# Attention scores from two fp32r parts in two row halves of the array, in place of three bf16 parts

## The chip, the cores and the metric

One Trainium2 chip; the kernel runs as one program on all 8 cores. Two cores share a batch element: each gets the whole 1024 tokens of the element and gives back 512 of them. The metric is the device time in microseconds (us) of the slowest core. The engines are called as in the profile: PE (TensorE matmul), PEld (its weight load), DVE (VectorE), ACT (ScalarE), POOL (GpSimd), SP (SyncE, which issues the DMAs).

## The reference

Two layers over x of shape (4, 1024, 256), float32; each is a layer norm and then the sum of x, an attention part and a feed-forward part. The change is in layer 1's attention.

```python
xn = _layernorm(x)
x = x + L0_attn(xn) + L0_ffn(xn)      # layer 0: cumulative pooling, and weights from a 16 entry table
xn = _layernorm(x)
# layer 1 attention, 16 heads of 16 features
qkv = einsum('bsd,ed->bse', xn, w_qkv) + b_qkv        # -> q, k, v per head
scores = einsum('bhqd,bhkd->bhqk', q, k) / sqrt(16)
probs = softmax(scores); out = einsum('bhqk,bhkd->bhqd', probs, v)
attn = einsum('bsd,ed->bse', out, w_o) + b_o
# layer 1 feed-forward: 8 routed experts, top 2 of them, and a shared one, silu(h g) * (h u) @ down
x = x + attn + (routed + shared)
```

## The kernel before

**Precision.** Matmul operands are split into parts, so that products keep float32's accuracy. Most matmuls use two fp32r parts (hi and lo) and three products (`split3`, L53 to L55). The attention scores use three bf16 parts of q and of k, made at the start of layer 1 and laid under each other in the rows of one operand, so that one matmul of 6 x 16 = 96 rows sums the six products that matter. `SLOTS` says which part of q meets which part of k in each 16 rows.

**Making the parts.** For each of the six blocks in `QK` (four of k, two of q, each 128 features by 512 tokens) PE makes the projection (`query_key`), ACT rounds it to bf16 (`first_part`, L1428), DVE takes the rest (`rest_of`, L1570), ACT rounds the rest (`second_part`, L1433) and POOL takes the third (`third_part`, L1074). SP stores the parts to HBM (`store_parts`, L1014) and loads them back with the head in its place (`load`, L1019), 12 DMAs for each of the four groups of four heads: `k_stack[g]` and `q_stack[g]` hold the four heads of a group side by side, in the same 96 rows.

**The maximum.** Softmax subtracts each query's maximum. The maxima are found by a first pass of the same matmuls with queries as output rows (`first_maximum`, L1189, for the first 38 blocks; `max_block`, L1267, for the other 90), which DVE reduces (L1564, L1654). Their negatives are split into three parts by POOL (`split_maxima`, L1099 to L1107), turned by PE (`turned_maxima`, L1249), copied by ACT (`m_rows`, L1521 and L1465) and put by one DMA (`turn_maxima`, L1035) into three more rows of `q_stack`; against them stand rows of ones in `k_stack`, which POOL writes by a memset of rows 96 to 127 (L1117). So the score matmul (`score_block`, L1259) of 99 rows gives scores less the maximum, which ACT exponentiates (L1453) into `probs`.

**Order.** Each engine's order is written out by hand; engines meet at semaphores. After layer 0 the stages are:
- A: normalisation of the tokens on DVE (`normalise`, L1678, first and second half), transposes on PE (L1142), q, k and v, the router. The router's weights come from a chain of small DVE operations (L1620 to L1643); PE needs them at L1346.
- B: the experts' chunks (`gate_and_up`, `down_chunk`, L1234 to L1238). One chunk takes 12 matmuls of 512 and 12 of 256 columns, and four first maxima are put between them, each by itself, all through PSUM bank 5.
- C and D: attention, 4 groups x 8 steps of 128 keys. In a step PE makes four scores of the next step and (C) four maxima of a later group in turn, and then the weighted values of this step (`weighted_values`, L1277: four heads in four groups of 32 columns of the array). Scores go round PSUM banks 0 to 2 and maxima round banks 3 to 5; a score waits for the exponential three scores back, a maximum for the reduction three maxima back. Steps of D have no maxima left to make; four of them take a piece of the last chunk (L53 to L55) instead.

POOL's and DVE's part at the start of layer 1 stands in this order: POOL takes low parts of weights (L1053, L1062), then the memsets of `v_sb`, `zeros` and `k_stack`, then third parts; DVE normalises, takes low parts, rests and values.

## Time and profile before

| | |
|---|---|
| runs | 391.5 and 407.33 us, median 399.41 |
| the profiled execution | 391.03 us; cores' spans 384.7 to 388.7 us, slowest core 5 |
| busy on the slowest core | PE 84%, DVE 74%, PEld 55%, ACT 51%, POOL 36% |
| chain of waits that ended last, by engine | PE 41%, DVE 11%, ACT 2% of the span |
| granted TensorE clock | 1.00 in every 10 us from 220 us on; 0.60 in 170 to 180, 0.67 in 180 to 190, 0.88 in 190 to 200 |
| stage A | 170 to 217 us |
| stage B, 11 chunks with weights of the router | 217 to 284 us |
| stage C, 21 steps with maxima | 284 to 346 us, 2.85 us a step |
| stage D, 11 steps | 346 to 378 us, 2.40 us a step at its fastest |
| SP's queue | issues nothing from 176.5 to 195.7 us |

How to read the profile: the granted clock is that of TensorE as a share of 2.4 GHz, so 0.50 is 1.2 GHz. A matmul's time in a row runs from its start to its modelled end; matmuls are pipelined, so what one costs in a stream is the distance between two starts. An idle time in brackets is the engine's wait before the row, with what ended it. Where a row has x4, it merges four instructions, and its time is that of all of them.

### The profile page before, as it was taken

How to read it: one execution, taken by the hardware profiler on the slowest of the kernel's cores; microseconds unless marked ns; L12 is line 12 of the kernel's file. 1: busy time of each engine (PE TensorE's matmuls, PEld its weight loads, DVE VectorE, ACT ScalarE, POOL GpSimd, SP SyncE). 2: the span in 40 equal slices, each digit the busy share in tenths (PEclk: the TensorE clock that was granted, in tenths of full speed). 3: DMA queues.
4: the chain of work that ended last, by engine and by line, in shares of the span. 5: the costliest groups of instructions: out<-in, count | busy, mean ns of one | idle time of the engine just before them, and what ended most of it. 6: DMA issues, size and time to landing. Idle time of an engine off the chain costs nothing.

```text
span 387.5 us, 4919 instructions; the slowest of 8 cores (384.7 to 388.7 us)
## 1 busy us (share of the span) xinstructions
PE 326.6 (84%) x1691; PEld 214.5 (55%) x1691; DVE 287.9 (74%) x429; ACT 199.0 (51%) x360; POOL 139.2 (36%) x134
## 2 busy tenths in 40 slices
PE   0499879987787989945898789989899999998975
PEld 0277547765676867933896667767632333322215
DVE  6999899869979598589748586777789888860004
ACT  4067966661343512322556334343477767777681
POOL 8300073077536362328556558665501001010000
PEclk9999989999999898986699899999999999999999
DMA  6890000096000000016045999000000000000001
GB/s 153 219 303 27 1 0 0 6 261 188 2 0 2 2 0 0 2 17 197 3 162 159 153 150 138 2 0 2 1 2 2 1 2 1 3 0 3 0 0 54
DMA packets 20977, 21.45 MB, mean 55 GB/s; under 512 B 3274, under 2 KB 18394, under 8 KB 20954
## 3 DMA queue, kind: packets, MB, share of 16 engines
q1 hardware_dynamic: 20954, 21.15, 23.0%
q8 instruction: 13, 0.21, 0.2%
q14 instruction: 10, 0.08, 0.1%
HBM read 18.21 MB, written 2.88 MB: 54 GB/s over the span
## 4 chain that ended last, share of the span: by engine, by line
PE 41%; DVE 11%; ACT 2%; issue 1%; DMA 1%; ACTq 0%
PE ps L1277 8%; PE ps L1259 7%; PE ps L1267 5%; DVE parts L1678 3%; PE ps L53 3%; PE ps L54 3%; PE ps L55 3%; PE ps L1189 2%; PE ps L1234 2%; PE ps L1238 2%; PE ps L1236 2%; ACT parts L1453 2%; DVE half_max L1564 1%; PE ps L1175 1%; PE ps L1177 1%
## 5 line engine op out<-in xcount | busy, mean ns | idle before, releaser
L1453 ACT ACTIVATE parts<-ps 128x512 f32<-128x512 f32 x128 | 65.8, 602 | 23.1 <-PE ps L1259 23.1
L356 PE MATMUL ps<-mask,table 128*128 128x464 f32 (+2 forms) x144 | 46.1, 448 | 19.6 <-DVE mask L632 19.1
L1654 DVE TENSOR_REDUCE half_max<-ps 128x1 f32<-128x512 f32 x90 | 56.0, 683 | 8.1 <-PE ps L1267 7.9
L632 DVE TENSOR_SCALAR mask<-region,entry 128x928 fp32r<-128x928 int32 (+2 forms) x72 | 54.4, 817 | 2.1 <-PE ps L356 2.0
L1259 PE MATMUL ps<-q_stack,k_stack 99*128 99x512 bf16 x128 | 45.3, 382 | 4.5 <-ACT parts L1453 3.2
L356 PEld LDWEIGHTS ps<-mask,table 128*128 128x128 f32 x144 | 27.1, 212 | 33.5 <-DVE mask L632 19.5
L1564 DVE TENSOR_REDUCE half_max<-ps 128x1 f32<-128x512 f32 x38 | 26.1, 687 | 12.0 <-PE ps L1189 12.0
L1277 PE MATMUL ps<-parts,v_sb 128*32 128x512 f32 x256 | 34.1, 605 | 0.1
L1267 PE MATMUL ps<-k_stack,q_stack 96*128 96x512 bf16 x90 | 33.7, 380 | 0.4 <-DVE half_max L1654 0.4
L1259 PEld LDWEIGHTS ps<-q_stack,k_stack 99*128 99x128 bf16 x128 | 11.7, 97 | 39.1 <-ACT parts L1453 24.7
L53 PE MATMUL ps<-xt_hi,gu_hi 128*128 128x512 f32 (+2 forms) x56 | 27.9, 498 | 1.3 <-DVE qkv L1585 1.3
L668 DVE RECIPROCAL stage<-stage 128x512 f32<-128x512 f32 x8 | 26.7, 3344 | 0.0
L301 POOL TENSOR_TENSOR hid_lo<-hid,hid_hi 116x512 fp32r<-116x512 f32 (+1 forms) x12 | 16.3, 1361 | 25.0 <-ACT hid_hi L558 25.0
L1661 DVE RECIPROCAL inv<-ps 128x16 f32<-128x16 f32 x4 | 1.0, 258 | 30.8 <-PE ps L1286 30.8
L1099 POOL TENSOR_TENSOR m_parts<-neg_max,zeros 128x16 bf16<-128x16 f32 x4 | 0.9, 220 | 63.6 <-DVE neg_max L1650 63.6
L53 PE MATMUL ps<-xt_hi,f_hi 128*116 128x512 f32 (+1 forms) x48 | 19.3, 402 | 4.8 <-DVE hid L649 4.8
L54 PE MATMUL ps<-xt_hi,gu_lo 128*128 128x512 f32 (+2 forms) x56 | 22.1, 395 | 0.0
L55 PE MATMUL ps<-xt_lo,gu_hi 128*128 128x512 f32 (+2 forms) x56 | 21.9, 391 | 0.0
L1080 POOL TENSOR_TENSOR hid_parts<-qkv,hid_parts 128x512 fp32r<-128x512 f32 (+1 forms) x13 | 17.2, 1324 | 13.0 <-ACT hid_parts L1446 13.0
L296 POOL TENSOR_TENSOR w_lo<-stage,w_hi 128x512 fp32r<-128x512 f32 x5 | 7.3, 1486 | 37.2 <-ACT w_hi L586 34.4
L1419 ACT ACTIVATE dn_hi<-dn 128x256 fp32r<-128x256 f32 (+2 forms) x14 | 5.8, 413 | 27.3 <-PE ps L1238 27.3
L552 ACT ACTIVATE hid<-ps 116x512 f32<-116x512 f32 (+1 forms) x12 | 7.1, 596 | 23.6 <-PE ps L55 15.0
(234 smaller groups left out, 835.9 us busy)
## 6 DMA issues: line engine op xcount, KB each, us to landing
k_stack<-k_parts SPq DMA_DIRECT2D x24, 128.0 KB, 6.3
region<-in_idx SPq DMA_DIRECT2D x5, 464.0 KB, 9.6
region<-in_idx SPq DMA_DIRECT2D x3, 512.0 KB, 10.8
k_parts<-parts SPq DMA_DIRECT2D x4, 384.0 KB, 2.6
q_stack<-q_parts SPq DMA_DIRECT2D x24, 64.0 KB, 6.8
region<-in_gate_w SPq DMA_DIRECT2D x2, 704.0 KB, 7.7
region<-in_up_w SPq DMA_DIRECT2D x2, 704.0 KB, 7.0
dn<-in_down_w SPq DMA_DIRECT2D x1, 1408.0 KB, 9.6
```

The costliest lines, as they stand in the source:

```text
L53: pe.matmul(out, w_hi, x_hi, start=first, stop=False, skip_group_check=True)
L54: pe.matmul(out, w_lo, x_hi, start=False, stop=False, skip_group_check=True)
L55: return pe.matmul(out, w_hi, x_lo, start=False, stop=last, skip_group_check=True)
L356: ins = pe.matmul(ps[:, (2 * i + h) % LOOK_BANKS, 0:cols], table[:, pair, :], mask[:, n % MASKS, h, 0:cols], start=(pair == 0), stop=(pair ...
L632: dve.tensor_scalar(mask[:, n % MASKS, :, 0:cols], idx[:, :, lo:lo + cols], entry[:, pair:pair + 1], None, ALU.is_equal).then_inc(mask_ok, 1)
L668: dve.reciprocal(sums[:, u, :], sums[:, u, :]).then_inc(recip_ok, 1)
L1259: pe.matmul(ps[:, n % 3, :], k_stack[hg][0:ROWS + PART, j, s * P:(s + 1) * P], q_stack[hg][0:ROWS + PART, j, :], start=True, stop=True).th ...
L1267: pe.matmul(ps[:, max_bank(g, u), :], q_stack[g][0:ROWS, j, qt * P:(qt + 1) * P], k_stack[g][0:ROWS, j, kh * BLK:(kh + 1) * BLK], start=Tr ...
L1277: ins = pe.matmul(o_ps[32 * j:32 * j + VW, :], v_sb[:, s, h, :], probs[:, s % 2, j, :], start=(s == 0), stop=(s == KT - 1))
L1453: act.activation(probs[:, s % 2, j, :], ps[:, (HG * t + j) % 3, :], ACT.Exp, scale=1.0 / HD ** 0.5).then_inc(exp_ok, 1)
L1564: dve.tensor_reduce(half_max[:, u // HU, u % HU:u % HU + 1], misc, AX.X, ALU.max, negate=True).then_inc(first_reduced, 1)
L1654: dve.tensor_reduce(half_max[:, g % 2, u:u + 1], ps[:, max_bank(g, u), :], AX.X, ALU.max, negate=True).then_inc(reduced, 1)
```

## The change

- q and k are split into two fp32r parts; `SLOTS` has three pairs (hi hi, lo hi, hi lo), so a head takes 48 rows. Heads 0 and 1 of a group lie in rows 0 to 47, heads 2 and 3 in rows 64 to 111 (`head_rows`), and a matmul of a head uses the row half of the array in which it lies.
- `second_part` and `third_part` are gone: ACT makes the high part (`high_part`), DVE the low (`low_part`). `parts` has five slots for six blocks, so the last one waits for the first store.
- The maxima are split in two by two POOL operations in place of five, and turned in float32. Two DMAs, one for each part, put them into rows 48 and 49 and 112 and 113.
- The ones are written to these rows of `k_stack` by eight DMAs on SP, ahead of the stores, from a row that layer 0 left in `spare`. The memset is gone.
- Loads: again 12 DMAs for each group, 3 slots x 2 halves for each of q and k.
- The order of heads: scores go 0, 2, 1, 3 (`TURN_ORDER`), maxima begin with heads 2 and 3 (`unit`), and in odd turns the maximum stands ahead of the score, so that neighbours lie in different halves.

```diff
-ROWS = 6 * HD
-SLOTS = ((0, 0), (1, 0), (2, 0), (0, 1), (1, 1), (0, 2))
+SPLIT = 2
+ROWS = 3 * HD
+TILE = P // 2
+HT = HG // 2
+SLOTS = ((0, 0), (1, 0), (0, 1))
+LOADS = 2 * 2 * len(SLOTS)
+TURN_ORDER = (0, 2, 1, 3)
+PART_SLOTS = 5
...
+def head_rows(j, n=ROWS):
+
+    return slice(j // HT * TILE, j // HT * TILE + n)
...
-    return u // (2 * QT), u // 2 % QT, u % 2
+    v = u // 2
+    return (1 - u % 2) * HT + v // (2 * QT), v // 2 % QT, v % 2
...
+        for g in range(NHG):
+            for half in range(2):
+                row = half * TILE + ROWS
+                sp.dma_start(k_stack[g][row:row + SPLIT, :, :].bitcast(F32).rearrange("p h (n t) -> p (h n) t", t=BLK),
+                             ones_row.rearrange("p (o t) -> p o t", o=1).broadcast_to([SPLIT, HT * NB, BLK])
+                             ).then_inc(ones_in, 16)
...
-            sp.dma_start(q_stack[g][ROWS:ROWS + PART, :, :], m_rows[:]).then_inc(m_in, 16)
+            for r in range(SPLIT):
+                sp.dma_start(q_stack[g][ROWS + r::TILE, :, :].bitcast(F32),
+                             m_rows[r * HG:(r + 1) * HG, :].bitcast(F32)).then_inc(m_in, 16)
...
-        def third_part(i):
-            wait(pool, part2, i + 1)
-            pool.tensor_tensor(parts[:, i, 2, :], rest[:, i % 2, :], parts[:, i, 1, :],
-                               ALU.subtract).then_inc(part3, 1)
...
-            pool.wait_ge(in_split, h * 4 + 1)
...
+            pool.wait_ge(in_split, h + 1)
+            pool.tensor_tensor(m_parts[:, 1, :], neg_max[:], m_parts[:, 0, :], ALU.subtract).then_inc(split_ok, 1)
...
-        for g in range(NHG):
-            pool.memset(k_stack[g][ROWS:P, :, :].bitcast(F32), TWO_ONES).then_inc(ones_ok, 1)
-            pool.wait_ge(ones_ok, g + 1)
...
-            pe.matmul(misc, q_stack[g][0:ROWS, j, q * P:(q + 1) * P], k_stack[g][0:ROWS, j, kh * BLK:(kh + 1) * BLK],
+            rows = head_rows(j)
+            pe.matmul(misc, q_stack[g][rows, j % HT, q * P:(q + 1) * P], k_stack[g][rows, j % HT, kh * BLK:(kh + 1) * BLK],
...
                 for j in range(HG):
+
+                    if units and j % 2:
+                        max_block(*units[j])
                     if s < STEPS - 1:
                         score_block(hg, s + 1, j)
                     elif hg < NHG - 1:
                         score_block(hg + 1, 0, j)
-                    if units:
+                    if units and j % 2 == 0:
                         max_block(*units[j])
...
-        def second_part(i):
-            wait(act, rest_ok, i + 1)
-            act.activation(parts[:, i, 1, :], rest[:, i % 2, :], ACT.Copy).then_inc(part2, 1)
+            if i >= PART_SLOTS:
+                wait(act, parts_out[i - PART_SLOTS], 16)
+            act.activation(parts[:, i % PART_SLOTS, 0, :], ps[:, QK_BANK[i], :], ACT.Identity,
+                           bias=qk_bias[:, c:c + 1]).then_inc(part_hi, 1)
...
-        def rest_of(i):
+        def low_part(i):
             c = QK[i][1]
-            wait(dve, part1, i + 1)
-            wait(dve, part3, i - 1)
-            dve.scalar_tensor_tensor(rest[:, i % 2, :], ps[:, QK_BANK[i], :], qk_bias[:, c:c + 1], parts[:, i, 0, :],
-                                     ALU.add, ALU.subtract).then_inc(rest_ok, 1)
+            wait(dve, part_hi, i + 1)
+            dve.scalar_tensor_tensor(parts[:, i % PART_SLOTS, 1, :], ps[:, QK_BANK[i], :], qk_bias[:, c:c + 1],
+                                     parts[:, i % PART_SLOTS, 0, :].bitcast(F32), ALU.add, ALU.subtract).then_inc(part_lo, 1)
```

POOL at the start of layer 1, before (L1112 to L1114 set `v_sb` and `zeros`, L1069 is `down_low`, L1062 `gate_up_low`, L1080 `hidden_low`):

```order
L1114 MEMSET zeros 128x16
L1117 MEMSET k_stack 32x2048 x4
L1074 TENSOR_TENSOR parts<-region,parts 128x512 x2
L1069 TENSOR_TENSOR dn_lo<-dn,dn_hi 120x256
L1074 TENSOR_TENSOR parts<-region,parts 128x512 x2
L1069 TENSOR_TENSOR dn_lo<-dn,dn_hi 120x256
L1074 TENSOR_TENSOR parts<-region,parts 128x512 x2
L1062 TENSOR_TENSOR gu_lo<-region,gu_hi 128x512
```

and the same place now, with its new line numbers (L1097 is `down_low`, L1090 `gate_up_low`, L1103 `hidden_low`):

```order
L1131 MEMSET zeros 128x16
L1097 TENSOR_TENSOR dn_lo<-dn,dn_hi 120x256 x2
L1090 TENSOR_TENSOR gu_lo<-region,gu_hi 128x512
L1103 TENSOR_TENSOR hid_parts<-qkv,hid_parts 120x512
L1097 TENSOR_TENSOR dn_lo<-dn,dn_hi 128x256
```

The four memsets and the six third parts are gone, and nothing stands in their place on POOL.

PE in one step of stage C, group 0's scores and group 1's maxima, before (L1277 is `weighted_values`, L1259 `score_block`, L1267 `max_block`):

```order
L1277 MATMUL ps1<-parts,v_sb 32x512 x4
L1259 MATMUL ps1<-q_stack0,k_stack0 128x512
L1267 MATMUL ps1<-k_stack1,q_stack1 128x512
L1259 MATMUL ps1<-q_stack0,k_stack0 128x512
L1267 MATMUL ps1<-k_stack1,q_stack1 128x512
L1259 MATMUL ps1<-q_stack0,k_stack0 128x512
L1267 MATMUL ps1<-k_stack1,q_stack1 128x512
L1259 MATMUL ps1<-q_stack0,k_stack0 128x512
L1267 MATMUL ps1<-k_stack1,q_stack1 128x512
```

and now (L1292, L1273, L1282 are the same three):

```order
L1292 MATMUL ps1<-parts,v_sb 32x512 x4
L1273 MATMUL ps1<-q_stack0,k_stack0 128x512
L1282 MATMUL ps1<-k_stack1,q_stack1 128x512 x2
L1273 MATMUL ps1<-q_stack0,k_stack0 128x512 x2
L1282 MATMUL ps1<-k_stack1,q_stack1 128x512 x2
L1273 MATMUL ps1<-q_stack0,k_stack0 128x512
```

The second and the fourth maximum stand ahead of their score now, so that the last matmul ahead of the weighted values is a score and no longer a maximum; eight matmuls there are as before.

## Rows read from the trace of the kernel before

**Rows 1.** The page, chain of waits that ended last: share of the span by line.
```profile
PE ps L1277 8%; PE ps L1259 7%; PE ps L1267 5%; DVE parts L1678 3%; PE ps L53 3%; PE ps L54 3%; PE ps L55 3%; PE ps L1189 2%; PE ps L1234 2%; PE ps L1238 2%; PE ps L1236 2%; ACT parts L1453 2%; DVE half_max L1564 1%; PE ps L1175 1%; PE ps L1177 1%
```

**Rows 2.** Line L1678 (shortest/median/longest in ns), and DVE's timeline: start us, us, instruction.
```profile
L1678 DVE TENSOR_SCALAR parts<-x_sb,rstd,shift x8: 407/1403/3202, 170.1 to 184.6; 128x256 f32<-128x256 f32 x8
...
182.66 3.86 DVE L1678 TENSOR_SCALAR parts<-x_sb,rstd,shift 128x256 f32<-128x256 f32 x2
```

**Rows 3.** Timelines of POOL and of SP's queue.
```profile
182.66 7.46 POOL L1117 MEMSET k_stack<- 32x2048 f32 x4
...
205.59 2.29 POOL L1074 TENSOR_TENSOR parts<-region,parts 128x512 bf16<-128x512 f32 x2 [5.20 <-ACT parts L1433]
...
223.56 2.69 SPq L1019 DMA_DIRECT2D k_stack<-k_parts  x6
```

**Rows 4.** PE's timeline; stretches of 1 us: PE, PEld, DVE, ACT, POOL busy, granted clock, DMA.
```profile
186.58 1.97 PE L1142 MATMUL ps<-ident,parts 128*128 128x128 f32 x8 [4.20 <-DVE parts L1678]
...
187.00:188.00 1.00, 1.00 (x7) 1.00 (x6) 0.00 (x0) 0.27 (x1) 1.00 (x1) 0.50 0.00 0
192.00:193.00 1.00, 1.00 (x8) 1.00 (x8) 1.00 (x3) 0.42 (x1) 0.00 (x0) 0.75 0.00 0
```

**Rows 5.** Timelines of DVE (router's chain) and PE.
```profile
206.12 0.68 DVE L1622 TENSOR_TENSOR score<-score,total 128x32 f32<-128x32 f32 x1
206.83 1.07 DVE L1624 TENSOR_TENSOR group<-score 128x16 f32<-128x16 f32 x1
...
210.99 0.19 DVE L1629 TENSOR_TENSOR kept_score<-score,g_rank 128x32 f32<-128x32 f32 x1
...
216.35 0.66 PE L1346 MATMUL ps<-ident_b,w_parts 128*96 128x128 bf16 x4 [2.31 <-DVE w_parts L1643]
```

**Rows 6.** PE's timeline in stage B.
```profile
228.91 0.39 PE L1189 MATMUL ps<-k_stack,q_stack 96*128 96x512 bf16 x1 [1.64 <-DVE half_max L1564]
...
230.19 0.39 PE L1189 MATMUL ps<-k_stack,q_stack 96*128 96x512 bf16 x1
...
235.55 0.39 PE L1189 MATMUL ps<-k_stack,q_stack 96*128 96x512 bf16 x1
```

**Rows 7.** PE's timeline in stage C, one step.
```profile
314.42 0.38 PE L1267 MATMUL ps<-k_stack,q_stack 96*128 96x512 bf16 x1
...
315.73 0.38 PE L1267 MATMUL ps<-k_stack,q_stack 96*128 96x512 bf16 x1
...
316.04 1.06 PE L1277 MATMUL ps<-parts,v_sb 128*32 128x512 f32 x8
...
317.04 0.39 PE L1259 MATMUL ps<-q_stack,k_stack 99*128 99x512 bf16 x1
...
317.27 0.38 PE L1267 MATMUL ps<-k_stack,q_stack 96*128 96x512 bf16 x1
```

**Rows 8.** DVE's timeline in the same step.
```profile
314.84 2.48 DVE L1654 TENSOR_REDUCE half_max<-ps 128x1 f32<-128x512 f32 x4 [0.23 <-PE ps L1267]
```

**Rows 9.** PE and PEld in stage D: values, turned maxima; transposes' end and fp32r matmuls.
```profile
347.93 1.07 PE L1277 MATMUL ps<-parts,v_sb 128*32 128x512 f32 x8
348.83 0.38 PE L1249 MATMUL ps<-ident_b,m_parts 128*12 128x128 bf16 x4
...
357.66 0.18 PEld L53 LDWEIGHTS ps<-xt_hi,gu_hi 128*112 128x112 f32 x1
357.77 0.18 PEld L54 LDWEIGHTS ps<-xt_hi,gu_lo 128*112 128x112 f32 x1
...
357.69 0.48 PE L53 MATMUL ps<-xt_hi,gu_hi 128*112 128x512 f32 x1
358.00 0.40 PE L54 MATMUL ps<-xt_hi,gu_lo 128*112 128x512 f32 x1
358.24 0.40 PE L55 MATMUL ps<-xt_lo,gu_hi 128*112 128x512 f32 x1
```

**Rows 10.** PE's timeline at the head of group 3.
```profile
352.30 0.81 PE L1259 MATMUL ps<-q_stack,k_stack 99*128 99x512 bf16 x3 [0.55 <-DMA q_stack<-m_rows]
```

155 lines of the change are left out of this document (74 added, 81 removed).

## The prediction

> **What bounds the kernel now.** I began with the spans of the cores, in the table above: they lie within 4 us, so I read the slowest, core 5. The profiled execution took 391.03 us; the runs of before are 391.5 and 407.33, so this execution stands at the lower of them and 2% below their median of 399.41. All sums are against 391.0. (A difference of about 2%, 8 us, is what a measurement of this kernel can tell from no change.)
>
> The chain of waits says what sets the end: by the table PE for 41% of the span, and DVE for 11%. By line [rows 1] PE's part is in many small pieces, and DVE's largest, 3%, is L1678, the normalisation of the tokens at the start of layer 1. So PE's pieces have to be read stage by stage, and that line by itself.
>
> Stage A, start of layer 1, 170 to 217 us. DVE's L1678 takes 0.41 us at best and 3.2 at worst [rows 2]. Its last two take 3.86 us together, from 182.66 on; at the same 182.66 POOL begins its four memsets of k_stack, 7.46 us or 1.87 each, two of which end with the two DVE operations [rows 2, 3]. So DVE is held while POOL works in SBUF. PE waits 4.20 us for the block, then runs at the lower clock (granted 0.50) until about 192.5 [rows 4]. Later the router's chain on DVE sets when PE gets the weights; PE waits 2.31 us for it [rows 5].
>
> Stage B, expert chunks, 217 to 284 us. PE is busy without a gap but for a few waits for DVE; the same place of the loop comes back after 5.36 us (230.19, 235.55), four of its matmuls being first maxima [rows 6].
>
> Stage C, attention with maxima, 284 to 346 us. A step takes 2.85 us on PE and returns to the same place: M0 at 314.42, M3 at 315.73, the weighted values at 316.04, S0 at 317.04, M0 at 317.27 (S a score matmul, M a maximum) [rows 7]. DVE has 2.48 us of reductions in a step, then idles [rows 8]. But DVE is in PE's ring: M3 waits for the reduction of M0. 0.42 us after M0 starts, the reduction begins (314.84); it takes 0.68; the 1.31 us from M0 to M3 are this wait as much as six matmuls of 0.22. So PE's work here can't be halved for a gain of its size.
>
> Stage D, 346 to 378 us, no maxima: a step is exp 0, S3, values, S0, exp 0 again.
>
> **The change, part by part.**
>
> 1. POOL's memsets of k_stack go (7.46 us), replaced by eight DMAs on SP, whose queue is empty from 176.5 to 195.7 us (table above); at 0.45 us each (six of its DMAs take 2.69 us [rows 3]) they need 3.6 us and are hidden. If they were late, the stores behind them would be; there are 15 us of room. The last two normalisations then take about 0.41 us: from 182.66 they end near 183.5, not 186.5. **-3.1 us**; ends 0 (the four are held by something else) and -3.1.
>
> 2. PE's wait before the second transposes falls from 4.20 to about 1.1 us. On this core the clock is back at half when the wait ends, and rises in the slice from 192 [rows 4]. At the full clock the 5.9 us up to 192.5 would take half: -2.9. Other cores have the low stretch elsewhere, and the slowest counts. **-2.0**; ends 0 and -2.9.
>
> 3. Six third parts leave POOL, six second parts leave ACT. Two third parts lie at 205.59 to 207.88 and hold two router operations on DVE to 0.68 and 1.07 us, where one of the same shape takes 0.19 [rows 3, 5]. That is 0.49 + 0.88 = 1.37 us on the path to L1346. **-1.3**; ends 0 and -1.4. ACT's six copies lie beside PE work: nothing. Stores carry 512 KB for 384, loads the same bytes in pieces twice as large, issued some 2 us earlier: nothing, with PE needing the first stack only at 223 and finding it without a wait.
>
> 4. The 38 first maxima become matmuls of 48 rows in one row half, each alone between matmuls of the full array. No row-half matmul is in this trace; the nearest is the change to the column parts and back. Into them: 0.31 us from M3 to the values where the spacing is 0.22, +0.09. Out of them: 1.00 to S0, but 0.90 to L1249, which is in column parts too, +0.10 [rows 7, 9]. In neither case is the next load done ahead (PEld's row begins with the matmul's), and an fp32r load that is not ahead costs 0.08 more: L53 to L54 0.31, L54 to L55 0.24 [rows 9]. Two changes of mode and two bare loads: 0.09 + 0.10 + 0.16 = 0.35 us. Times 38 is 13.3; a few are hidden in the waits for DVE (1.64 us at 228.9 [rows 6]), so I take 0.30: **+11.4**; ends 0 and +13.3. I take it near the upper end since the column parts are the only row there is. The Trainium skill, "TensorEngine Tiling (Array Packing)", Key Properties, says that changing the tiling mode, and not just the tile, drains TensorE; by this rule the sum stays as it is, and if only its other statement there held, that tiles work independently, this term would be 0 and the sum +0.6.
>
> 5. Stage C: 21 steps. Loads of 128 columns follow each other by 0.11 us in fp32r (357.66, 357.77) [rows 9]. Column parts do overlap (eight matmuls of 512 in 1.00 us, 0.125 each), so I assume that row halves do, paced by their loads. New loop: M0 to M3 1.31 + 0.08 (load of M3 after its wait) = 1.39; M3 now stands ahead of S3, not behind it, +0.11; to the values 0.31; 1.00; S0 and M0 0.22. Sum 3.03 for 2.85: **+3.8**. Ends: loads of one half wholly beside the other 1.31 + 0.01 + 0.31 + 1.00 + 0.10 = 2.73, -2.5; no overlap at all 1.39 + 0.23 + 0.31 + 1.00 + 0.34 = 3.27, +8.8.
>
> 6. Stage D: 7 steps with two bare fp32r loads, 0.16 each, and 4 in which L53 to L55 stand between values and S0, one change of mode more, about 0.28. **+2.2**; ends 0 and +2.5.
>
> 7. The maxima's rows go by two DMAs in place of one, the second issued 0.45 us later. PE waited for that DMA (0.55 us at 352.30 [rows 10]) at the heads of three groups: up to 1.4. POOL's split is 0.9 us shorter, but PE takes it in its own order. **+1.0**; ends 0 and +1.4.
>
> Sum: -3.1 - 2.0 - 1.3 + 11.4 + 3.8 + 2.2 + 1.0 = **+12.0**, 403 us.
>
> **Rivals.**
> - **R1, a row half costs no change of mode.** Term 4 is 0: 391.6 us, no change. For it: the 96-row maxima among 128-row matmuls cost their plain 0.23 us. Against it: the column parts.
> - **R2, the other side: faster.** The mode is free and the idle half loads while the other streams, so that stage C goes down to 2.73 us a step, bounded by the reduction of M0 and not by loads; the clock holds in stage A. -3.1 - 2.9 - 1.4 - 2.5 + 0.5 = -9.4: 381.6 us. The 0.5 is what is left of terms 6 and 7. It decides from 0.04 us or less of cost per first maximum, since 38 x 0.04 is 1.5 and 383 is the bound. For it: stage A's gain rests on rows; against it: bare loads have to vanish after waits.
> - **R3, halves don't overlap** and modes cost: term 5 is +8.8, 408 us. For it: two matmuls never overlapped in full-array rows. If the halves neither overlap nor cost a change, it is 396.6.
> - **R4, the clock falls** to its lower level in attention: the values (1.00 us) and two matmuls of 0.22 double, 1.44 x 32 steps = 46 us more than the forecast, 449 us. Against it: the granted clock is 1.00 in every stretch there (table above).
>
> **How the numbers follow.** Chances: forecast 0.44, R1 0.27, R2 0.13, R3 0.13, R4 0.03. The forecast's own range is 396 to 408 (term 4 half gone; terms 2 and 5 at their ends). The range over the cases, leaving out half of R2 and R4 and the edge of R3, is 384 to 411. Faster than 383 us: most of R2, 0.13 with a sliver of R1. Within 2%: R1, the rest of R2, a fifth of the forecast: 0.35. Slower than 399: 0.52.
>
> **What would show it.** Step 1: the last two L1678 at 0.4 us, PE's wait under 1.5. Step 2: clock 1.00 through the second transposes. Step 3: the router's two operations near 0.2 us. Step 4: the loop of stage B at 5.36 + 4 x 0.3 = 6.6 us; 5.4 would be R1. Step 5: the step at 3.03 us (2.73: R2; 3.27: R3), and a score and a maximum starting 0.11 us apart. Step 6: steps of 2.56 us where 2.40 stood. The forecast is wrong above all if the matmul behind a lone row-half one starts 0.23 us after it.
>
> The Trainium skill, "SBUF — State Buffer", on the shared pair of ports, says that DVE and GpSimd hold it exclusively, the loser blocking for the whole instruction. By this rule the normalisations end with the POOL operations, and the trace agrees (3.86 us for two beside memsets, 0.41 for one at best); without it, term 1 would be 0 and the sum +15.1.

## The result, and the profile after

The changed kernel takes 406.46 us (median of 12 runs, 403.4 to 429.61), the kernel before in the same sitting 399.53 us (median of 10). The ratio is **1.0399, with a 95% interval of 1.0367 to 1.0432: slower by 4%**. The medians differ by less, 1.7%, because they take in disturbed runs, which the ratio leaves out. The profiled execution took 403.4 us, 12.4 more than the 391.03 of before; the forecast for it was 403.0. So the sum fits one execution, and is still too small: 12.0 on 391.0 is 3.1%, and the ratio says 3.7 to 4.3%, some 15.6 us. Below it will turn out that the near hit is luck: it is made of one term with the wrong sign and one effect without a term.

The spans of the cores are the first thing to read. They no longer lie within 4 us:

```profile
core: us from the first to the last instruction, mean granted TensorE clock
...
core 3: 401.6 us, clock 0.945
core 4: 401.3 us, clock 0.940
...
core 6: 393.0 us, clock 0.965
core 7: 392.4 us, clock 0.965
```

Six cores need 399.6 to 401.6 us and two need 392.4 and 393.0. The chain of waits of the slowest core by line, beside [rows 1]: score (L1273) and maximum (L1282) matmuls weigh less, and DVE's reduction of maxima (L1665) has come in.

```profile
PE ps L1292 7%; PE ps L1273 4%; DVE half_max L1665 4%; PE ps L53 4%; PE ps L1202 4%; PE ps L55 3%; PE ps L54 3%; PE ps L1282 3%; DVE parts L1689 2%; PE ps L1247 2%; PE ps L1249 2%; PE ps L1251 2%; DMA q_stack<-qkv_hi 1%; ACT parts L1469 1%; PE ps L1301 1%
```

**Stage A gained what was expected.** First DVE's timeline on core 5 of the kernel before (start us, us, instruction), then DVE's and PE's on core 3 of the changed one, with the idle time before a row in brackets; they answer [rows 2, 4, 5]:

```profile
178.17 8.36 DVE L1678 TENSOR_SCALAR parts<-x_sb,rstd,shift 128x256 f32<-128x256 f32 x4
```

```profile
177.12 5.21 DVE L1689 TENSOR_SCALAR parts<-x_sb,rstd,shift 128x256 f32<-128x256 f32 x4
182.38 1.09 PE L1154 MATMUL ps<-ident,parts 128*128 128x128 f32 x8 [1.07 <-DVE parts L1689]
...
200.78 0.19 DVE L1632 TENSOR_TENSOR score<-score,total 128x32 f32<-128x32 f32 x1
201.00 0.17 DVE L1634 TENSOR_TENSOR group<-score 128x16 f32<-128x16 f32 x1
...
209.23 0.42 PE L1361 MATMUL ps<-ident_b,w_parts 128*96 128x128 bf16 x4 [2.02 <-DVE w_parts L1653]
```

Four normalisations take 5.21 us for 8.36 (the last two 0.39 and 0.40 us for 1.97 each), PE's wait is 1.07 for 4.20, and its eight transposes take 1.09 us for 1.97, which is the full clock for the lower one; the router's two operations 0.19 and 0.17 for 0.68 and 1.07. PE reaches the router's transposes at 209.23, where the slowest core before reached them at 216.35.

**Stage B lost it.** PE on core 7, which answers [rows 6]; L1202 is the first maximum, the other lines are products of the whole array:

```profile
219.16 0.50 PE L1202 MATMUL ps<-k_stack,q_stack 48*128 48x512 f32 x1
...
222.27 0.50 PE L1202 MATMUL ps<-k_stack,q_stack 48*128 48x512 f32 x1
222.70 0.50 PE L53 MATMUL ps<-xt_hi,gu_hi 128*128 128x512 f32 x1
...
225.96 0.49 PE L1202 MATMUL ps<-k_stack,q_stack 48*128 48x512 f32 x1
```

From 219.16 to 225.96 the loop comes back after 6.80 us, for 5.36. The product behind a first maximum starts 0.43 us after it, where full-array products follow each other by 0.23.

**Stage C is quicker, not slower.** One step on core 7, which answers [rows 7]:

```profile
289.10 0.49 PE L1282 MATMUL ps<-k_stack,q_stack 48*128 48x512 f32 x1 [0.35 <-DVE half_max L1665]
289.11 0.49 PE L1273 MATMUL ps<-q_stack,k_stack 50*128 50x512 f32 x1
289.53 1.06 PE L1292 MATMUL ps<-parts,v_sb 128*32 128x512 f32 x8
290.52 0.49 PE L1273 MATMUL ps<-q_stack,k_stack 50*128 50x512 f32 x1
290.53 0.73 PE L1282 MATMUL ps<-k_stack,q_stack 48*128 48x512 f32 x2
...
291.84 0.50 PE L1282 MATMUL ps<-k_stack,q_stack 48*128 48x512 f32 x1 [0.34 <-DVE half_max L1665]
```

M3 and S3, in different halves, start 0.01 us apart, each with its own load (PEld's rows begin with them), and the step takes 2.74 us (289.10 to 291.84) for 2.85. PE now stands 0.35 us a step for DVE's reduction.

**Stage D.** First the kernel before on core 7, then the changed kernel, a plain step of each: ScalarE's row says how long it waited for the score that the matmul below it gives.

```profile
367.54 2.06 ACT L1453 ACTIVATE parts<-ps 128x512 f32<-128x512 f32 x4 [0.33 <-PE ps L1259]
...
368.19 0.10 PEld L1259 LDWEIGHTS ps<-q_stack,k_stack 99*128 99x128 bf16 x1 [0.75 <-ACT parts L1453]
368.19 0.39 PE L1259 MATMUL ps<-q_stack,k_stack 99*128 99x512 bf16 x1 [0.26 <-ACT parts L1453]
```

```profile
372.86 2.07 ACT L1469 ACTIVATE parts<-ps 128x512 f32<-128x512 f32 x4 [0.54 <-PE ps L1273]
373.51 0.18 PEld L1273 LDWEIGHTS ps<-q_stack,k_stack 50*128 50x128 f32 x1 [0.89 <-ACT parts L1469]
373.51 0.50 PE L1273 MATMUL ps<-q_stack,k_stack 50*128 50x512 f32 x1 [0.45 <-ACT parts L1469]
```

The exponentials take 2.06 and 2.07 us; ScalarE's idle time between the steps goes from 0.33 to 0.54, and so the step from 2.40 to 2.61.

**And the clock falls**, which it did not before. Stretches of core 3 and of core 7: busy us of PE, PEld, DVE, ACT, POOL, then the granted clock.

```profile
290.00:297.00 7.00, 7.00 (x30) 2.22 (x30) 4.25 (x8) 3.53 (x8) 0.00 (x0) 0.53 0.01 2
...
358.60:369.00 10.40, 9.69 (x32) 3.49 (x31) 0.68 (x2) 4.69 (x10) 0.00 (x0) 0.51 0.01 2
```

```profile
290.00:297.00 7.00, 6.30 (x46) 2.22 (x38) 6.24 (x11) 4.98 (x10) 0.00 (x0) 1.00 0.01 4
...
358.60:369.00 10.40, 9.03 (x46) 3.16 (x45) 0.68 (x2) 6.20 (x12) 0.00 (x0) 1.00 0.00 0
```

On core 3 PE is granted its lower level of 1.2 GHz for almost all of both stretches and does 62 matmuls there; core 7, at 2.4 GHz, does 92. Cores 0 to 5 have such stretches. Cores 6 and 7 have none up to the last two steps of D; on core 7 the clock is then at 0.50 from 376.2 to 379.6 us.

Each low stretch of stage C begins within 0.6 us of the first values matmul, and each of stage D 7.5 to 8.8 us behind the first one of D. On core 3 PE was busy for 5.23 of the 7 us ahead of the first values, where the kernel before has 5.83 on core 7; in the first 8 us of D the two are close, 6.50 and 6.63. So what differs ahead of the fall in D is hardly the time in which PE works.

The books, in us, from the start of the router's transposes, the first values matmul, and the same matmul 20 and 30 steps on; core 7 is a core without a low stretch but for the end of the last of these steps, and the last column sets the slowest cores (3 against 5) side by side:

| part | core 7 | slowest cores |
|---|---|---|
| to the router's transposes (A) | 214.69 to 206.11: -8.6 | -7.1 |
| to the first values (B) | 68.67 to 80.68: +12.0 | +10.5 |
| 20 steps of C | 58.95 to 58.42: -0.5 | +1.7 |
| 10 steps of D | 28.60 to 31.56: +3.0 | +6.4 |
| the rest | +1.2 | +1.4 |
| span | 385.3 to 392.4: +7.1 | 388.7 to 401.6: +12.9 |

In C and D the slowest core has 1.7 - (-0.5) + 6.4 - 3.0 = 5.6 us more than core 7; that is its low clock. The 1.2 and 1.4 us of the rest are a low clock too: cores 2 and 5, whose clock is at 1.00 there until the very end, need 14.4 us for it as before. And the -0.5 of C is made of two parts: 14 plain steps gain some 0.11 us each, 1.5 in all, and the six steps around its two changes of group lose 1.0.

### The profile page after: what moved, and what is told of

The parts are those of the page before. It is cut to its first block, busy times and chain, and to the rows that moved or that the text cites. A ratio compares the mean times of both kernels' runs of the same rounds, so it can differ in the third digit from the quotient of the medians.

```text
span 401.6 us, 4906 instructions; the slowest of 8 cores (392.4 to 401.6 us)
## 1 busy us (share of the span) xinstructions
PE 337.8 (84%) x1691; PEld 220.0 (55%) x1691; DVE 282.6 (70%) x429; ACT 196.0 (49%) x354; POOL 122.3 (30%) x112
## 4 chain that ended last, share of the span: by engine, by line
PE 40%; DVE 12%; ACT 2%; DMA 1%; issue 1%; SPq 0%; DVEq 0%; ACTq 0%
PE ps L1292 7%; PE ps L1273 4%; DVE half_max L1665 4%; PE ps L53 4%; PE ps L1202 4%; PE ps L55 3%; PE ps L54 3%; PE ps L1282 3%; DVE parts L1689 2%; PE ps L1247 2%; PE ps L1249 2%; PE ps L1251 2%; DMA q_stack<-qkv_hi 1%; ACT parts L1469 1%; PE ps L1301 1%
## 5 line engine op out<-in xcount | busy, mean ns | idle before, releaser
L1665 DVE TENSOR_REDUCE half_max<-ps 128x1 f32<-128x512 f32 x90 | 56.0, 682 | 10.4 <-PE ps L1282 10.4
L1273 PE MATMUL ps<-q_stack,k_stack 50*128 50x512 f32 x128 | 47.0, 482 | 6.9 <-ACT parts L1469 4.8
L1273 PEld LDWEIGHTS ps<-q_stack,k_stack 50*128 50x128 f32 x128 | 20.8, 198 | 36.2 <-ACT parts L1469 23.9
L1282 PE MATMUL ps<-k_stack,q_stack 48*128 48x512 f32 x90 | 34.1, 468 | 7.2 <-DVE half_max L1665 7.2
L1292 PE MATMUL ps<-parts,v_sb 128*32 128x512 f32 x256 | 37.2, 655 | 0.0
L53 PE MATMUL ps<-xt_hi,gu_hi 128*128 128x512 f32 (+2 forms) x56 | 26.5, 474 | 0.0
L1282 PEld LDWEIGHTS ps<-k_stack,q_stack 48*128 48x128 f32 x90 | 15.2, 194 | 17.3 <-DVE half_max L1665 17.0
L53 PE MATMUL ps<-xt_hi,f_hi 128*116 128x512 f32 (+1 forms) x48 | 19.2, 400 | 4.8 <-DVE hid L649 4.8
L1103 POOL TENSOR_TENSOR hid_parts<-qkv,hid_parts 128x512 fp32r<-128x512 f32 (+1 forms) x13 | 17.0, 1306 | 18.6 <-ACT hid_parts L1462 18.6
L1122 POOL TENSOR_TENSOR m_parts<-neg_max,zeros 128x16 fp32r<-128x16 f32 x4 | 0.9, 220 | 67.5 <-DVE neg_max L1660 67.5
L1090 POOL TENSOR_TENSOR gu_lo<-region,gu_hi 128x512 fp32r<-128x512 f32 (+2 forms) x14 | 17.8, 1274 | 11.6 <-ACT gu_hi L1431 11.6
```

The lines of the kernel that those rows point to most:

```text
L53: pe.matmul(out, w_hi, x_hi, start=first, stop=False, skip_group_check=True)
L1273: pe.matmul(ps[:, n % 3, :], k_stack[hg][rows, j % HT, s * P:(s + 1) * P], q_stack[hg][rows, j % HT, :], start=True, stop=True).then_inc(s ...
L1282: pe.matmul(ps[:, max_bank(g, u), :], q_stack[g][rows, j % HT, qt * P:(qt + 1) * P], k_stack[g][rows, j % HT, kh * BLK:(kh + 1) * BLK], st ...
L1292: ins = pe.matmul(o_ps[32 * j:32 * j + VW, :], v_sb[:, s, h, :], probs[:, s % 2, j, :], start=(s == 0), stop=(s == KT - 1))
L1665: dve.tensor_reduce(half_max[:, g % 2, c:c + 1], ps[:, max_bank(g, u), :], AX.X, ALU.max, negate=True).then_inc(reduced, 1)
```

## The experiments

Theory A: the price in stage B is the array's change of shape around a lone row-half product. Its rivals: fp32r itself, or the new order. For the clock there were three: theory 1, that two halves side by side leave PE less time in work; theory 2, that half of the array's rows in use is enough, whatever the time; theory 3, the same as a share of rows, time with 48 of them not counting in full. Kernels of one sitting share the runs of the kernel before. The runs fell on more than one chip; where two ratios come from different sittings I say so and go by the steps within the traces. In the sittings of runs 3, 5 and 7 to 13, two to eight cores of each profiled execution are granted a clock of 0.81 from 86 to 246 us, with spells of 0.50 in it, ahead of stage C (in run 7 two cores from 188 to 347 us), and the kernel before takes some 399 us there, at a mean clock of 0.89 to 0.90 on most of its cores, for 393 us at 0.94 to 0.95 in the sitting of runs 1, 2, 4 and 6. So that stretch is not the change's doing.

**1. First maxima over the whole array.**
```
-pe.matmul(misc, q_stack[g][rows, ...], k_stack[g][rows, ...], ...)
+pe.matmul(misc, xt_hi[:, OWN, 0, (u % QT) * P:(u % QT + 1) * P], xt_hi[:, OWN, 1, :], ...)
```


> The changed kernel, with one edit: each first maximum (the score product of the first group of heads, one in every 5 or so matmuls of the loop in which the layer's router, expert and projection work runs, stage B) is a full-array fp32r product of other data that already lies in SBUF, 128 rows by 128 columns of weights against the same 512 moving columns. The maxima of the first group are therefore not those of its scores; nothing else is left out. Theory A (the price of the change in stage B is the row half: each lone 48-row fp32r matmul between full-array ones costs two switches of the array's shape and two weight loads that nothing covers, 0.36 us): loop of stage B back from 6.80 us to 5.3 to 5.5, 38 x 0.36 = 13.7 us less, time 0.965 to 0.98 of the changed kernel's, that is 1.00 to 1.01 of the kernel before. Theory B (the price is fp32r itself, or the new order in which two products of different heads alternate, not the row half): loop stays at 6.5 or more, time 1.035 to 1.045 of the kernel before. The stretches of lower granted clock in stages C and D, if they come from these stages' own matmuls, stay, and with them some 8 us.

Measured: 1.0073 [1.0049, 1.0098] of the kernel before, for 1.0399 in another sitting. PE in stage B, core 7; the two are one loop apart, with three other first maxima between them:

```profile
221.90 0.40 PE L1202 MATMUL ps<-xt_hi 128*128 128x512 f32 x1
...
227.45 0.40 PE L1202 MATMUL ps<-xt_hi 128*128 128x512 f32 x1
```

5.55 us, for 5.36 before and 6.80 with row halves: 0.05 each is fp32r, 0.31 is the row half. Theory A holds. The low clock stayed in C, on all eight cores, and in D seven cores fall, for 7 to 20 us, where in the changed kernel it is six for 10 to 14.

**2. The kernel before with first maxima of 48 rows.**
```
-q_stack[g][0:ROWS, ...], k_stack[g][0:ROWS, ...]
+q_stack[g][0:ROWS // 2, ...], k_stack[g][0:ROWS // 2, ...]
```


> The kernel before, with one edit: each first maximum takes rows 0 to 47 of its two stacks in place of 0 to 95 (bf16, half of its products left out, so the maxima of the first group of heads are not exact). Nothing else differs. Theory A1 (the switch of the array's shape and the uncovered weight load cost whatever the type): loop of stage B 5.36 -> 6.3 to 6.8 us, 0.25 to 0.36 per first maximum, time +9 to +14 us, ratio 1.025 to 1.035. Theory A2 (the load of bf16 weights is quick, some 0.03 us against the 0.11 that an fp32r load takes uncovered, so most of the 0.36 is fp32r): 0.1 to 0.2 each, +4 to +8 us, 1.01 to 1.02. Theory B (a row half costs nothing by itself): within 1 us, 1.00.

Measured: 1.0196 [1.0168, 1.0223], +7.7 us. Core 7, one loop:

```profile
229.36 0.39 PE L1189 MATMUL ps<-k_stack,q_stack 48*128 48x512 bf16 x1
...
235.74 0.39 PE L1189 MATMUL ps<-k_stack,q_stack 48*128 48x512 bf16 x1
```

6.38 us: 0.26 for each, with bf16. The loop is in A1's range, the time in A2's: 38 x 0.26 is 9.9, of which the waits for DVE in stage B hide some. So most of the 0.36 is the row half whatever the type, and 48 rows cost more here than 96.

**3. Each first maximum twice.**
```
+pe.matmul(misc, q_stack[g][rows, ...], k_stack[g][rows, ...], start=True, stop=True)
 pe.matmul(misc, q_stack[g][rows, ...], k_stack[g][rows, ...], ...).then_inc(first_ps, 1)
```


> The changed kernel with each first maximum issued twice in a row, both in the same row half, to the same bank with the same result. If the switches of the shape make up the price: the second one costs its stream alone, 0.21 us, and the loop of stage B goes from 6.80 to 7.65 us (4 in a loop). If each row-half product pays for its own load besides: 0.32 us each, loop 8.1. If a row half is slow in itself (0.36 more each): loop 9.1.

Core 6, one loop, each pair being L1202 and L1204:

```profile
224.56 0.49 PE L1202 MATMUL ps<-k_stack,q_stack 48*128 48x512 f32 x1
224.89 0.39 PE L1204 MATMUL ps<-k_stack,q_stack 48*128 48x512 f32 x1
...
232.30 0.49 PE L1202 MATMUL ps<-k_stack,q_stack 48*128 48x512 f32 x1
```

7.74 us, 0.94 more for four, 0.23 each: a second row-half product costs what any product costs. So 0.36 is paid once for going into the row half and back, not for each product in it.

**4. The kernel before with the ones by DMA alone.**
```
-for g in range(NHG):
-    pool.memset(k_stack[g][ROWS:P, :, :].bitcast(F32), TWO_ONES).then_inc(ones_ok, 1)
-    pool.wait_ge(ones_ok, g + 1)
+pool.memset(ones_row[:], TWO_ONES).then_inc(ones_ok, 1)
...
+for g in range(NHG):
+    sp.dma_start(k_stack[g][ROWS:ROWS + PART, :, :]..., ones_row....broadcast_to(...)).then_inc(ones_in, 16)
```


> The kernel before with the part of the change in stage A alone: the rows of ones below each k_stack come by DMA from a small row in SBUF (3 partitions by 256 words, set once by GpSimd), in place of four memsets over 32 partitions by 4096 words on GpSimd. Third parts stay on GpSimd and bf16 scores stay. All is computed. Theory A (GpSimd's memsets slow VectorE's tensor_tensor beside them and hold up the chain to the first expert matmul): VectorE's second four subtractions 8.36 -> 5.2 us each, transposes of the router's weights 3 us earlier or more, time -3 to -6 us, ratio 0.985 to 0.993. Rival (what freed VectorE was that GpSimd had no third parts to do): -1 us or nothing, 0.997 to 1.00. Rival with the other sign (the DMAs from one row, 2 KB descriptors to 3 partitions, stand in SP's queue ahead of the stores of the parts and delay the loads of the stacks): first maxima begin with a DMA wait, +1 to +3 us.

(The memsets that go are 32x2048 words each, as [rows 3] has them; the 4096 is their count in bf16, and a piece of the DMAs is 1 KB.) Measured: **0.9862 [0.9844, 0.9880]**, 5.4 us faster than the kernel before. Core 7:

```profile
177.68 5.28 DVE L1682 TENSOR_SCALAR parts<-x_sb,rstd,shift 128x256 f32<-128x256 f32 x4
...
201.41 0.69 DVE L1626 TENSOR_TENSOR score<-score,total 128x32 f32<-128x32 f32 x1
202.13 1.07 DVE L1628 TENSOR_TENSOR group<-score 128x16 f32<-128x16 f32 x1
```

The normalisations have their whole gain and the router's two operations, beside third parts on POOL, have none. That parts terms 1 and 2 from term 3 by a run: the mean start of the router's transposes over the eight cores is 214.5 us before, 210.1 here and 208.0 in the changed kernel, so 4.4 us belong to the memsets and 2.1 to the third parts. Stage A is the same in other kernels too, which shows how far this holds: 215.5 in run 2, whose stage A is that of the kernel before, and 209.2 and 208.7 in runs 1 and 6, which have that of the changed one. So the memsets' part is 4.4 to 5.4 us, the third parts' 0.9 to 2.1. This kernel is faster than both: the change's one good part needs nothing of the rest.

**5. The memsets put back into the changed kernel**, on columns of v_sb.
```
+for n in range(4):
+    pool.memset(v_sb[P - 32:P, :, :, HD + 1:VW], 0.0).then_inc(fill_ok, 1)
+    pool.wait_ge(fill_ok, n + 1)
```


> The changed kernel with four memsets of 32 partitions on GpSimd (32x1920 words each, to columns of v_sb that it has just set to the same zeros) at the place where the kernel before had the four of k_stack. All is computed. Together with the kernel before with ones by DMA it splits the gain of stage A. If the memsets are the cause of VectorE's slow subtractions: L1689's second four 5.2 -> 8.4 us, TensorE reaches the transposes of the router's weights some 4 us later, time +3 to +5 us, 1.008 to 1.013 of the changed kernel's. If the missing third parts were the cause: less than 1 us.

Measured: 1.0437 [1.0412, 1.0462] of before, in another sitting than the changed kernel's two (1.0399 and 1.0345), which is too loose for 3 us. Within the trace, core 2:

```profile
177.79 6.51 DVE L1693 TENSOR_SCALAR parts<-x_sb,rstd,shift 128x256 f32<-128x256 f32 x4
182.43 5.27 POOL L1135 MEMSET v_sb<- 32x1920 f32 x3
```

6.51 us, not the 8.4 that I had expected: the memsets began at 182.43, when only the last normalisation was still to come. The mean start of the router's transposes on cores 0 to 3 is 210.4 for 208.5. The direction is that of run 4, the size about half.

**6. Everything over the whole array.** As in 1, and for scores and maxima too.
```
-pe.matmul(ps[:, n % 3, :], k_stack[hg][rows, ...], q_stack[hg][rows, ...], ...)
+pe.matmul(ps[:, n % 3, :], xt_hi[:, OWN, 0, turn * P:(turn + 1) * P], xt_hi[:, OWN, 1, :], ...)
```


> The changed kernel with every score, every maximum and every first maximum as a full-array fp32r product of other data of the same 128 columns of weights and 512 moving columns, in the new order. The attention's numbers are not those of its scores; all other work, the loads and stores of the stacks too, stays. Theory A (row halves: two products of different halves run side by side, which takes 0.2 us a step from TensorE, so it stands idle longer and the granted clock falls to the lower level in stages C and D): stage C's step 2.74 -> 2.9 to 3.0 us (TensorE's columns as before), stage D's plain step 2.61 -> 2.4, no stretch at granted clock 0.5 after 220 us on any core; stage B as in the run with full first maxima alone. Time 0.98 to 0.99 of the run with full first maxima, 0.99 to 1.00 of the kernel before. Theory B (the lower clock comes from something else that the change brought: the longer waits for VectorE, ScalarE or the second DMA of maxima): stretches at 0.5 of some 7 and 10 us stay on cores 0 to 5, time 1.01 of the kernel before.

Measured: 1.0057 [1.0037, 1.0078]. Theory A had the clock right and both steps wrong. A step of stage C is 3.17 us, not 2.9 to 3.0: fp32r at full width costs 0.32 a step over bf16, and the halves had taken off 0.43. A plain step of D is 2.61, not 2.4, exactly as with halves. So D's loss is fp32r in one place, the score that ScalarE waits for, which has nothing to cover it: PEld's row there went from 0.10 to 0.18 us and PE's from 0.39 to 0.50. In the four steps with L53 the row halves do cost: 3.30 here for 3.51. The clock stays at 1.00 in C and D on all cores (core 3's 0.96 in D is the tail).

**7. All scores and maxima in one row half**, so that no two overlap.
```
-rows = head_rows(j, ROWS + SPLIT)
+rows = head_rows(j % HT, ROWS + SPLIT)
```


> The changed kernel, but in stages C and D every score and every maximum reads the lower row half of the stacks (the heads of the upper half take the data of the lower, so the attention of half of the heads is not theirs). Type, rows (48 and 50), order and shape of every product stay; what goes is that two neighbours can run side by side. First maxima stay as in the changed kernel. Theory 1 (two halves at once take time from TensorE, it stands idle more, and the granted clock falls for that): stage C step 2.74 -> 3.1 to 3.2 us as in the run with full products, no stretch at 0.50 in stages C and D, time within 1 per cent of the changed kernel's either way. Theory 2 (half of the array's rows in use, whether side by side or not, lets the clock fall): step 3.1 to 3.2 us and the stretches at 0.50 stay and are as long or longer, time 1.02 to 1.04 of the changed kernel's. If the two halves do not overlap after all, the step stays at 2.74.

Measured: 1.1256 [1.1229, 1.1283] of the kernel before, some 8% above the changed kernel of other sittings: far outside theory 1's one per cent and beyond theory 2's four. The step at full clock is 3.17 us, as theory 1 and 2 both said, so overlap is worth the 0.43 by itself. But cores 2, 3 and 6 run at 0.50 for 34 to 78 us of stage C, with steps of 5.57 us. (On cores 2 and 3 the clock is 0.81 ahead of and behind the 0.50.) Theory 1, that the overlap is to blame, falls: here nothing overlaps, PE is busier, and although only three cores fall in C, for six in the changed kernel, they stay low for 34 to 78 us, for 3 to 7.

**8 and 9. The whole-array kernel of run 6 with 72 and with 50 of 128 rows.**
```
-xt_hi[:, OWN, 0, turn * P:(turn + 1) * P], xt_hi[:, OWN, 1, :]
+xt_hi[0:72, OWN, 0, turn * P:(turn + 1) * P], xt_hi[0:72, OWN, 1, :]
```


> As the run in which every score, maximum and first maximum is a full-array fp32r product of other data, but with 72 of the 128 rows of weights and of moving data (the attention's numbers are not those of its scores). 72 rows do not fit a row half. If a product's shape, not its rows, is what costs: loop of stage B 5.5 to 5.6 us as with 128 rows. If the clock goes by rows in use: stretches at 0.50 after 280 us on two cores or more; if it goes by the shape: none, as with 128 rows. Stage C step 3.17 us, stage D plain step 2.61 us at full clock.

> The same with 50 rows, all in the lower row half, so that no two run side by side. Both ideas say here that the clock falls in stage C and D on three cores of eight or more, as in the run with the real data in one half; if it does not, the real data or the reading from two stacks were the cause. Loop of stage B 6.8 us (first maxima lone row halves again), stage C step 3.17, stage D 2.61 at full clock.

Medians 413.2 and 446.68 us, beside 399.45 for before in that sitting. The loop of stage B is 5.55 us with 72 rows and 6.8 with 50: the array's shape sets that price. The clock is another matter. Stage C on core 7, of run 6 (128 rows), run 8 (72) and run 9 (50): busy us, then the granted clock.

```profile
275.00:345.00 70.00, 68.91 (x353) 33.38 (x355) 55.16 (x93) 50.28 (x91) 0.88 (x4) 1.00 0.01 2
```
```profile
275.00:345.00 70.00, 68.94 (x281) 33.17 (x280) 44.99 (x75) 41.31 (x75) 0.88 (x4) 0.78 0.00 1
```
```profile
275.00:345.00 70.00, 68.25 (x230) 34.94 (x228) 35.48 (x57) 30.06 (x52) 4.11 (x7) 0.61 0.00 1
```

Core 7 falls early in the last two, and a low clock itself keeps PE busy longer. So the fair comparison is ahead of the fall: core 7 of runs 6 and 8 in the 7 us ahead of the first values matmul, which stands at 279.1 us in both.

```profile
272.10:279.10 7.00, 6.12 (x28) 3.99 (x27) 6.14 (x11) 4.37 (x8) 0.89 (x1) 1.00 0.00 1
```
```profile
272.10:279.10 7.00, 6.12 (x28) 3.99 (x27) 6.12 (x11) 4.38 (x8) 0.91 (x1) 1.00 0.00 1
```

The work is the same to 0.02 us; the first core then stays at 2.4 GHz, the second is at 1.2 GHz for 31 us. On the cores that keep their clock PE is busy for 55.4 to 56.0 of the first 56 us of C in all three runs. With 128 rows no core lost its clock, with 72 four of eight did, with 50 six of eight in C, four of them for 78 us. So the shape is not what the clock goes by (72 rows don't fit a row half, and the loop of stage B shows no change of shape), and PE's busy time alone isn't either: with fewer rows more cores fall, and for longer.

**10 to 13. More work in stage D's idle time, or other products in one stage.**
Run 10 adds two whole-array products ahead of a step's fourth score, run 11 two of 48 rows of q_stack and k_stack in the same place; run 12 has stand-ins as in run 6 for the scores of D alone, and a run with C whole the reverse, for scores of C and all maxima.
```
+if hg * STEPS + s > NHG * STEPS - 11 and turn == HG - 1:
+    for k in range(2):
+        pe.matmul(misc, xt_hi[:, OWN, 0, k * P:(k + 1) * P], xt_hi[:, OWN, 1, :], start=True, stop=True)
```


> The changed kernel, and in stage D (from the second step without maxima on) two full-array fp32r products of 128x128 by 512, whose results nobody reads, ahead of the fourth score's wait for ScalarE, where TensorE stands for 0.46 us a step. Theory 1 (TensorE's idle time in stage D is what the clock falls for): the second stretch at 0.50 (358 to 369 us on core 3) is gone or shorter on cores 0 to 5, the one at the start of stage C (290 to 297) stays; plain steps 2.6 to 2.8 us, time 0.985 to 0.995 of the changed kernel's. Theory 2 (the clock falls for something else): the stretch stays as long, steps grow by up to 0.9 us inside it, time 1.00 to 1.02.

> As the changed kernel with two added products a step in stage D, but the added ones are row-half products too (48 rows by 128 columns, the same 512 moving columns and the same place ahead of the wait for ScalarE), with results that nobody reads. With full-array ones stage D ran at full clock on all eight cores. Theory 1 (TensorE's time in work decides): the same here, no stretch at 0.50 between 355 and 385 us. Theory 3 (it is the share of the array's rows in use, and time with 48 rows does not count in full): stretches of 7 us and more at 0.50 in stage D stay on half of the cores or more. Plain steps at full clock 2.6 to 2.9 us in both.

> The mirror of the run with full products in stage C: here the scores of stage D (from the step without maxima on) are full-array fp32r products of other data, those of stage C and all maxima stay row halves; the attention's numbers are not those of its scores. If each stage's own row halves lower its clock: stretches at 0.50 at the start of stage C on most cores, none in stage D on any. If stage D's follow from what came before in stage C: 7 us and more in stage D on most cores. Plain steps of stage D 2.61 us at full clock in any case, because ScalarE's wait for one score after the other sets them. Time 0.98 to 0.99 of the changed kernel's.

> The changed kernel with all scores and maxima of the 21 steps of stage C as full-array fp32r products of other data (the attention's numbers are not those of its scores); the scores of stage D, and the first maxima of stage B, stay row halves. It tells whether stage D's low clock is of its own making. Theory 1 (each stage's own row halves): stage C's step 3.17 us at granted clock 1.00 on every core, stage D's low stretch of some 10 us stays on most cores. Rival (stage D's follows from stage C's): no stretch at 0.50 after 220 us on any core. Time 0.99 to 1.02 of the changed kernel's.

The changed kernel was run again beside three of them, and once both remedies together (13 is run 1's edit and run 10's):

> The changed kernel once more, nothing edited, beside the three that follow. It says how far its stretches of lower granted clock repeat: six of eight cores at 0.50 for 3 to 7 us from 290 us on and for 10 to 14 us from 357 us on in the profile on record, time 1.03 to 1.045 of the kernel before.

> Both remedies at once: first maxima as full-array fp32r products of other data (the first group's maxima are not those of its scores) and two added full-array products a step in stage D. If the price of the change is the row half in stage B (13 us less) and the low clock in stages C and D (5 us less for D's), minus stage A's gain: time 0.955 to 0.97 of the changed kernel's, 0.99 to 1.00 of the kernel before. If the filler only moved the stretches elsewhere: 0.965 to 0.975, and they stand in stage C.

Counted from the stretches 275 to 345 and 345 to 385 us of every core (granted clock under 1.00 in the first, under 0.92 in the second, which leaves the tail out):

| kernel (run) | ratio to before | low in C, cores | low in D, cores |
|---|---|---|---|
| changed | 1.0399 | 6 | 6 |
| changed again | 1.0345 [1.0248, 1.0442] | 6 | 6 |
| first maxima whole (1) | 1.0073 | 8 | 7 |
| memsets back (5) | 1.0437 | 5 | 7 |
| first maxima twice (3) | one round, 419.27 to 399.45 us | 7 | 2 |
| two whole products added in D (10) | 1.0276 [1.0256, 1.0296] | 2 | 0 |
| two row-half products added in D (11) | 1.0227 [1.0178, 1.0276] | 6 | 0 |
| scores whole in D alone (12) | 1.0202 [1.0071, 1.0332] | 4 | 0 |
| both remedies (13) | 1.0038 [0.9976, 1.0100] | 7 | 0 |
| C whole, D in halves | 1.0483 [1.0411, 1.0555] | 0 | 1 |
| all whole (6) | 1.0057 | 0 | 0 |

One row each of stage D, of the changed kernel again (core 1) and of 10 and 11 (core 7 of each):

```profile
345.00:385.00 40.00, 34.96 (x182) 12.24 (x180) 12.91 (x24) 24.96 (x49) 0.44 (x2) 0.87 0.01 1
```
```profile
345.00:385.00 40.00, 37.66 (x208) 14.06 (x210) 13.59 (x25) 27.19 (x54) 0.45 (x2) 1.00 0.01 1
```
```profile
345.00:385.00 40.00, 37.04 (x207) 14.83 (x204) 6.58 (x14) 28.03 (x53) 0.44 (x2) 1.00 0.00 1
```

Added products whose results nobody reads make the kernel quicker: run 11 against the changed kernel of the same sitting is 408.15 to 412.64 us. Over the five kernels with stages C and D as changed 28 of 40 cores lose the clock in D, over the four that give PE more to do in it 0 of 32 (in the first 8 us of D on core 7, 7.54 and 7.42 us of work in runs 10 and 11 and 6.77 in run 12, for 6.48). Run 11 answers between theory 1 and theory 3 for stage D as theory 1 has it: row-half products serve as well there. Together with runs 7 to 9: both the time in work and the rows in work speak, and neither alone does. The run with C whole and D in halves says that it isn't D alone either: only one core of eight fell in D, against its theory 1, which said most. Its time goes with 3.17 for 2.74 us in C, as expected. Run 12 came out at 407.37 for 412.64 us, 0.987, and with 4 cores low in C where most were expected. Run 13 measured 399.07 for 412.64 us, 0.967, within its range: without the row half in stage B and the low clock in D the two kernels are level, the gain of stage A paying for the slower steps of D.

**Not settled.** Why a certain core falls and its neighbour does not, with the same program. A part of it is on record: over the twelve kernels with fewer than 128 rows in fp32r products of stage C (the changed one, twice, and runs 1, 3, 5 and 7 to 13), 44 of the 50 cores without the long stretch at 0.81 fall in C, and 20 of the 46 with it. So counts in C from different runs compare loosely, and above all the two of run 10, where all eight cores have that stretch. Runs 6, 8 and 9 hold by the cores without it: 0 of 8, 3 of 4 and 6 of 6. Open too is why whole products in C save D's clock. The data are not needed for a fall: run 9 with other data falls as run 7 does with the kernel's own; whether they add to it was not tried. And these counts come from one profiled execution of each kernel.

## Why the prediction was right or wrong

- **Term 1, -3.1** (normalisations): right; four in 5.21 us for 8.36, PE's wait 1.07 where 1.1 was said, and run 4 gives it alone.
- **Term 2, -2.0** (clock in stage A): right; the eight transposes take 1.09 us for 1.97. Terms 1 and 2 together are 4.4 to 5.4 us by run 4, where 5.1 was said.
- **Term 3, -1.3** (third parts): right in its rows (0.19 and 0.17 us), 0.9 to 2.1 us by the difference of kernels. All of stage A: -7.1 on the slowest cores, -6.4 said.
- **Term 4, +11.4**: right in mechanism and size; stage B took +12.0 on core 7 and +10.5 on the slowest cores. Each is 0.36 us, 0.35 was worked out and 0.30 taken. Its division was off: run 2 shows 0.26 for the two changes of shape with bf16, not 0.19, and fp32r adds 0.05 and a further 0.05 in the half. R1, at 0.27, is out: the product behind a lone first maximum starts 0.43 us after it, not 0.23.
- **Term 5, +3.8: the step that failed, and by its sign.** The step is 2.74 us, for a forecast of 3.03 and a lower end of 2.73. I had let each row-half load of 0.11 us stand in the other half's way ("paced by their loads"); in the trace score and maximum start 0.00 to 0.01 us apart. Piece by piece, with what was said behind it: M0 to M3 1.31 us (1.39), M3 to S3 0.01 (0.11), on to the values 0.42 (0.31), to S0 0.99 (1.00), to M0 0.01 (0.22). What sets the step is DVE's reduction of M0, with PE standing 0.35 us, as the lower end and R2 had it. The halves would be worth 0.43 a step if fp32r did not take 0.32 of it back.
- **Terms 6 and 7, +2.2 and +1.0**: somewhat small together. D has +3.0 on core 7, and the changes of group in C, two of the three that term 7 counts, stand in the books of C with their 1.0: 4.0 for 3.2. How much of that is the second DMA was not taken apart. The plain step is 2.61 (2.56 said), the L53 steps 3.51 for 3.19, +0.32 (0.28 said).
- **R4, the clock, at 0.03 and all or nothing: the second step that failed.** I priced only a clock that is low through all 32 steps, 46 us, and weighed it against a granted clock of 1.00 in the kernel before, which has 96 and 99 rows in every score and maximum and so says little of 48 and 50. It came for 3 to 14 us at a time on six cores of eight, and cost the slowest 5.6 us in C and D. As a partial effect it belonged into the sum, with a bound of its own.

With term 5 at -0.5 and all else as forecast the sum would have been +7.7, 398.7 us. The clock's 5.6 us brings it back to 404.3, near what the profiled execution took. So the forecast of 403.0 was met by two errors that cancel, and the ratio of the runs, 3.6 us above it, is not explained by the profiled execution: its slowest core has 401.6 us at a mean clock of 0.945, and in ten more of its runs the slowest core has 402.7 to 406.6 us at 0.924 to 0.945. The chance of slower, 0.52, was small mostly for R1's 0.27, a row half at no cost, for which spoke only the 96-row maxima, and those are no row halves. The range, 384 to 411, holds the median of 406.46.

The rule drawn on for term 4, from the Trainium skill, "TensorEngine Tiling (Array Packing)", Key Properties, agrees with what was measured: going into a row half and back costs 0.26 us with bf16, and a second product in the same half no more than its 0.23 (run 3). That the price is a drain no trace here shows. Its other statement there, that tiles work independently, agrees with stage C (halves start 0.01 us apart, and are worth 0.43 us a step by run 7): it is no choice between the two, as I had set it up, but one for each stage. With the rule on the shared ports from the Trainium skill, "SBUF — State Buffer", run 4 agrees: without the memsets the four normalisations take 5.28 us.

## What to carry to other kernels

Count the places where a row-half product stands alone between products of the whole array: each costs 0.36 us here, a second behind it 0.23 like any other, so such products belong together or not in halves at all. Two halves side by side pay only where PE is the bound; where DVE or ScalarE takes the freed time, PE's work gets thinner and the clock may fall, so the granted clock of every core has to be read after each change that takes rows or work from TensorE. And take a change apart before judging it: its smallest part, the ones by DMA, was worth 1.4% on the kernel before, and the rest cost more than that.
